# Attention over 64 tokens on eight cores: the tail with wider matmuls for pair 14, the last residual in PSUM, and smaller stores

## The edit

Pair 14's weighted sum uses a stationary operand of 64 queries instead of 32, so 32 matmuls instead of 64. The exponentials of pairs 14 and 15 are stored in plain query order. The residual of pair 15 is no longer copied to SBUF: the last addition reads it from PSUM (vr_banks). So the weighted sum of pair 13 goes to kq_banks (it was vr_banks) and that of pair 15 to score_banks (it was kq_banks). The tiles of pairs 10 to 14 are stored two tiles at a time.

```
+    WIDE = {LAST - 1}
+    SINGLE_STORES = range(LAST - 5, LAST)
...
-            banks = {LAST - 2: vr_banks, LAST: kq_banks}.get(q, ctx_banks)
+            banks = {LAST - 2: kq_banks, LAST: score_banks}.get(q, ctx_banks)
...
+        def flat_probs(q):
+            half = probs_t[q // 2 % P_RING][:, :, :, :, :].rearrange("p n u hp k -> p (n u hp k)")
+            return half[:, q % 2 * 1024:q % 2 * 1024 + 1024].rearrange("p (u hp q) -> p u hp q", u=2, hp=HP)
...
-                    if q % 2 == 1 and q < LAST:
+                    if q in SINGLE_STORES:
+                        store(2 * q, 2, finished, q + 1)
+                    elif q % 2 == 1 and q < LAST:
                         store(2 * q - 2, GT, finished, q + 1)
...
-            store(TILES - 4, 2, finished, LAST)
             store(TILES - 2, 1, last_finished, 1)
...
                 if q == LAST - 2:
-                    pe.wait_ge(vr_copied, PAIRS)
+                    pe.wait_ge(exped, LAST)
...
-                        for n in range(QB):
+                        for n in range(0, QB, 2 if q in WIDE else 1):
+                            to = slice(BLOCK * n, BLOCK * (n + 2) if q in WIDE else BLOCK * (n + 1))
+                            if q in DMA_PAIRS:
+                                stationary = probs_t[q // 2 % P_RING][:, n, 2 * q % GT + u, hp, :]
+                            else:
+                                stationary = flat_probs(q)[:, u, hp, to]
                             last = nc.tensor.matmul(
-                                ctx_of(q)[BLOCK * n:BLOCK * n + BLOCK, u].rearrange(
-                                    "p (j hp) e -> p j hp e", j=2)[:, :, hp, :],
-                                probs_t[q // 2 % P_RING][:, n, 2 * q % GT + u, hp, :],
-                                v_blocks[q % V_RING][:, u, n // 2, hp, :, :], start=True, stop=True)
+                                ctx_of(q)[to, u].rearrange("p (j hp) e -> p j hp e", j=2)[:, :, hp, :],
+                                stationary, v_blocks[q % V_RING][:, u, n // 2, hp, :, :], start=True, stop=True)
...
-                nc.scalar.activation(res_sb[q % R_RING][:, :, :], vr_psum(q)[:, :, F:2 * F],
-                                     ACT.Copy).then_inc(vr_copied, 1)
+                if q < LAST:
+                    last = nc.scalar.activation(res_sb[q % R_RING][:, :, :], vr_psum(q)[:, :, F:2 * F], ACT.Copy)
+                last.then_inc(vr_copied, 1)
...
-                        probs_t[q // 2 % P_RING][:, :, 2 * q % GT + u, :, :].rearrange("p n hp k -> p hp n k"),
-                        turn_psum(q)[:, 512 * u:512 * u + 512].rearrange("p (hp n k) -> p hp n k", hp=HP, n=QB),
+                        flat_probs(q)[:, u, :, :],
+                        turn_psum(q)[:, 512 * u:512 * u + 512].rearrange("p (hp q) -> p hp q", hp=HP),
...
-                nc.vector.tensor_tensor(out_sb[g % O_RING][:, 2 + u, :], res_sb[LAST % R_RING][:, u, :],
+                nc.vector.tensor_tensor(out_sb[g % O_RING][:, 2 + u, :], vr_psum(LAST)[:, u, F:2 * F],
```

More of the change, by code:

```diff
@@ L202, in _ @@
             for i in range(O_RING):
-                stores = len(range(i, groups, O_RING)) + (2 if (groups - 1) % O_RING == i else 0)
+                stores = sum(3 if g == groups - 1 else 2 if 2 * g in SINGLE_STORES else 1
+                             for g in range(i, groups, O_RING))
                 sp.wait_ge(stored[i], 16 * stores)
@@ L462, in copy_vr @@
                     for j in range(2):
-                        nc.scalar.activation(v_blocks[q % V_RING][64 * j:64 * j + 64, :, b, :, j, 0:ATT],
-                                             v[:, :, j, :, :], ACT.Copy)
-                nc.scalar.activation(res_sb[q % R_RING][:, :, :], vr_psum(q)[:, :, F:2 * F],
-                                     ACT.Copy).then_inc(vr_copied, 1)
+                        last = nc.scalar.activation(v_blocks[q % V_RING][64 * j:64 * j + 64, :, b, :, j, 0:ATT],
+                                                    v[:, :, j, :, :], ACT.Copy)
+                if q < LAST:
+                    last = nc.scalar.activation(res_sb[q % R_RING][:, :, :], vr_psum(q)[:, :, F:2 * F], ACT.Copy)
+                last.then_inc(vr_copied, 1)
             def exp(q):
```

## The computation

```
x: (512, 64, 128)   W_Q, W_K, W_V: (8, 128, 32)   W_res: (128, 256)   fp32
Q = einsum('bnd,hdk->bhnk', x, W_Q)    K, V likewise
attn = softmax(einsum('bhnk,bhmk->bhnm', Q, K) * 32**-0.5)
ctx = einsum('bhnm,bhmk->bhnk', attn, V), transposed and reshaped to (512, 64, 256)
return relu(ctx + x @ W_res)
```

## Where the time went without the edit

| | |
|---|---|
| median of 3 executions | 109.71 us (109.55 to 110.16) |
| profiled execution, own time | 108.76 us |
| its span, slowest core / all cores | 107.0 us / 106.3 to 107.0 us |
| PE (matmul) busy | 96.0 us, 90% |
| DVE (VectorE) busy | 77.8 us, 73% |
| ACT (ScalarE) busy | 77.5 us, 72% |
| POOL (GpSimd) busy | 58.2 us, 54% |
| mean granted TensorE clock of the cores | 0.978 to 0.989 |

### Its profile

How to read it: one execution, slowest core, us unless ns; L and a number is a source line. 1 busy time by engine, 2 the same in 40 slices (tenths; PEclk the granted TensorE clock), 3 DMA queues, 4 the chain that set the end, 5 groups by cost and what they waited for, 6 DMA issues and landing times.

```text
span 107.0 us, 5320 instructions; the slowest of 8 cores (106.3 to 107.0 us)
## 1 busy us (share of the span) xinstructions
PE 96.0 (90%) x2370; PEld 77.6 (72%) x2370; DVE 77.8 (73%) x101; ACT 77.5 (72%) x151; POOL 58.2 (54%) x92
## 2 busy tenths in 40 slices
PE   5999999999999999999999999999999999977100
PEld 2367697887988887878797878787878878867000
DVE  1535998988986979797979797979696736654730
ACT  4130677898987797969696969696979759796310
POOL 7008976591396198609870897079504952244400
PEclk9999999999999999999999999999999999999985
DMA  1889800084065217453655273466436452714991
GB/s 37 232 156 195 348 18 6 25 234 131 8 189 165 54 29 198 136 176 84 193 143 164 91 198 109 136 152 167 139 80 227 127 169 75 198 35 137 208 214 39
DMA packets 10135, 14.50 MB, mean 135 GB/s; under 512 B 2080, under 2 KB 6688, under 8 KB 9984
## 3 DMA queue, kind: packets, MB, share of 16 engines
q1 hardware_dynamic: 8480, 11.15, 37.6%
q0 software_dynamic: 1344, 2.76, 9.9%
q10 hardware_dynamic: 288, 0.26, 0.8%
HBM read 2.62 MB, written 4.19 MB: 64 GB/s over the span
## 4 chain that ended last, share of the span: by engine, by line
PE 90%; issue 3%; DVE 2%; ACT 1%
PE kq_banks L284 26%; PE vr_banks L284 21%; PE score_banks L321 19%; PE ctx_banks L381 14%; PE ctx_banks L391 5%; PE kq_banks L381 1%; PE vr_banks L381 1%; PE score_banks L364 1%; PE kq_banks L364 1%; DVE context_sb L593 1%; ACT qT L446 1%; DVE context_sb L606 0%; DVE out_sb L616 0%; ACT out_sb L494 0%; DVE zeros L637 0%
## 5 line engine op out<-in xcount | busy, mean ns | idle before, releaser
L463 ACT ACTIVATE v_blocks<-vr_banks 64x256 f32<-64x256 f32 x60 | 23.0, 383 | 10.6 <-PE vr_banks L284 9.5
L558 DVE TENSOR_REDUCE row_max<-score_banks 128x16 f32<-128x1024 f32 x16 | 19.6, 1223 | 11.6 <-PE score_banks L321 11.6
L251 POOL TENSOR_TENSOR out_sb<-res_sb,context_sb 128x512 f32<-128x512 f32 x15 | 19.2, 1282 | 14.7 <-DVE context_sb L593 14.7
L234 POOL TENSOR_TENSOR x_lo<-x_in,x_hi 128x256 fp32r<-128x256 f32 x15 | 11.0, 736 | 22.9 <-DVE x_hi L621 17.6
L321 PE MATMUL score_banks<-kT,qT 32*64 32x64 f32 x1024 | 22.2, 223 | 0.7 <-ACT qT L446 0.2
L169 POOL DMA_DIRECT2D probs_t<-probs x42 | 20.9, 505 | 3.2 <-ACT probs L474 3.2
L321 PEld LDWEIGHTS score_banks<-kT,qT 32*64 32x64 f32 x1024 | 17.8, 132 | 5.9 <-ACT qT L446 2.0
L284 PE MATMUL kq_banks<-x_hi,w_lo 128*128 128x256 f32 x60 | 19.7, 328 | 0.0
L381 PEld LDWEIGHTS ctx_banks<-v_blocks,probs_t 128*32 128x32 f32 x896 | 13.7, 110 | 6.0 <-issue 5.9
L582 DVE STREAM_TRANSPOSE turned<-shifted 128x1024 f32<-128x1024 f32 x14 | 17.4, 1246 | 0.5
L567 DVE TENSOR_TENSOR shifted<-score_banks,row_max 128x1024 f32<-128x1024 f32 x14 | 17.1, 1225 | 0.5
(11 more groups left out here) (61 smaller groups left out, 112.2 us busy)
## 6 DMA issues: line engine op xcount, KB each, us to landing
probs_t<-probs SPq DMA_DIRECT2D x70, 64.0 KB, 2.5
out<-out_sb SPq DMA_DIRECT2D x7, 512.0 KB, 4.2
probs_t<-probs POOLq DMA_DIRECT2D x42, 64.0 KB, 2.2
x_in<-x_t SPq DMA_DIRECT2D x1, 1024.0 KB, 11.8
x_in<-x_t SPq DMA_DIRECT2D x1, 512.0 KB, 9.1
w_in<-w_t SPq DMA_DIRECT2D x2, 128.0 KB, 3.1
x_in<-x_t SPq DMA_DIRECT2D x1, 256.0 KB, 4.9
w_in<-w_t SPq DMA_DIRECT2D x1, 256.0 KB, 7.0
```

What stands on the lines that cost most here:

```text
L234: nc.gpsimd.tensor_tensor(x_lo[:, c], x_in[:, c], x_hi[:, c].bitcast(fp32), ALU.subtract).then_inc(x_split, 1)
L251: nc.gpsimd.tensor_tensor(out_sb[i][:, u, :], res_sb[q % R_RING][:, :, :], context_sb[q % C_RING][:, :, :], ALU.add).then_inc(added, 1)
L463: nc.scalar.activation(v_blocks[q % V_RING][64 * j:64 * j + 64, :, b, :, j, 0:ATT], v[:, :, j, :, :], ACT.Copy)
L558: nc.vector.tensor_reduce(out=row_max[q % 2][:, :], in_=score_banks[:, :].rearrange("p (h k) -> p h k", k=N), axis=AX.X, op=ALU.max).then_ ...
```

## A guess before measuring

The prediction took a chain through PE, DVE, ACT and the last store to set the end in the last 13 us: 109.71 - 1.19 = 108.52 us, predicted as 108.5, 8 times in 10 between 107.7 and 109.3.

## Measured

Run time went down by 0.77%.

The kernel after took 108.74 us (median), the kernel before 109.56 us in the runs beside it; the ratio is 0.9923, with a 95% interval of 0.9895 to 0.9951. So the change makes it 0.8% faster, about 0.84 us. The profiled execution of the kernel before, 108.76 us, was quicker than its median; that of the kernel after took 108.61 us.

The account below looks back on a forecast made before the run.

Parts of the forecast that it names:

- The wait of 2.07 us before the last matmul: TensorE, slowest core, pair 15: a wait for code at a 256-instruction boundary, gone once 32 matmuls of pair 14 are dropped.
- Additions of 0.42 us: DVE's two last additions, pair 15: 0.42 us each with the residual from PSUM, where the first took 1.08.
- The chain gets 1.19 us shorter: Tail through PE, DVE, ACT and last store: DVE's second addition starts at 100.91 instead of 102.10, 1.19 us earlier.
- The wide blocks: Pair 14's sum on TensorE: may shorten its 1.14 us by up to half, counted only in the range.
- The change of banks: The other PSUM banks: expected to lie off the path, with no time counted.
- Those 1.19 us reach the end: End of the kernel: relu and last store follow as before, so 109.71 - 1.19 = 108.52 us.
- Smaller stores "should take little": Output stores at the end: they spread the traffic and take little from the store issued at 103.00.
- The rival: Ahead of pair 14: earlier stores delay PE's code, a gap of some 2 us moves there, 110.4 us; slower given 0.07.

## Looking back

### Why the prediction was nearly right in size and wrong in its cause

The main cause of the gain is the smaller stores, which suffice for all of it: with the tiles of pairs 10 to 13 stored two by two instead of four by four and nothing else changed, the kernel took 0.9927 of the time before (0.9896 to 0.9959), as the whole change did (0.9923, 0.9895 to 0.9951). In the kernel before, two stores of 512 KB waited for both of their pairs, so the DMA engines moved 10 GB/s from 96 to 98 us on core 0 and were full from 100 to 104 us at 212 to 214 GB/s. The last store of 128 KB, whenever it was issued (101.91 to 104.62 us), was followed by the end of the span at 106.3 to 107.0 us. With two tiles at a time 131 GB/s went out from 96 to 98 us, and the last store took 2.47 us in place of 3.57 in the mean of the cores. That this relief of the DMA engines is how the smaller stores gain is read from these rows, and it fits the run without pair 14's store, which took a further 0.7 us off (its last store took 2.54 us to the end, against 3.34). The rest of the change is not without worth by itself: with the large stores kept, it took 0.9948 of the time before (0.9912 to 0.9984). The two gains do not add, and their intervals overlap; in one profiled execution of each, the time from the start of pair 12 to the end fell by 1.36 us with the smaller stores alone, by 0.74 with all but them, and by 1.37 with both.

- **The wait of 2.07 us before the last matmul is for code and will go: it went, as forecast.** It stood at 1.52 to 3.17 us on all eight cores and is gone on all. With two warm-up matmuls fewer at the start of the program it was gone as well, and the gap ahead of pair 14 moved into pair 14's sum, so it hangs on the position in the instruction stream. The Trainium skill, "Runtime: NRT & Kernel Launch", section "Instruction fetch mechanics", says that instructions are refilled in blocks of 16 KiB, 256 instructions, and that crossing a boundary is mostly hidden. The traces agree with the block (18 packets, 0.29 MB in all, on the instruction queue, and 127 matmuls with their weight loads, 254 instructions, from one gap to the next) and not with "hidden" for this stretch. That the wait is for code is inferred from its place; no row shows the fetch that it waits for.
- **Additions of 0.42 us: right.** Both took 0.42 us with the residual in PSUM, where the first had taken 1.08 beside GpSimd; the first still runs beside GpSimd (101.02 us, within 100.56 to 101.82, on the slowest core). The Trainium skill, "GPSIMD Engine Reference", section "Specifications", lists GpSimd's SBUF interfaces as contended by VectorE instructions with two SBUF inputs; the addition has one such input now, and the trace agrees.
- **The chain gets 1.19 us shorter: right.** From the start of pair 14's sum to the issue of the last store it took 6.12 us in the mean of the cores before (5.47 to 7.12) and 4.89 after, 1.23 less. The wide blocks, which might have shortened pair 14 by up to half of 1.14 us, gave nothing of it by their own speed: 1.16 us for 32 matmuls against 1.14 for 64, and pair 15 started 0.16 us later behind pair 14. What they did was to shorten the program. The change of banks, held to be off the path, put a wait of some 0.2 us for ScalarE ahead of pair 13 on five of the eight cores; its share of the time was not measured.
- **Those 1.19 us reach the end, "with relu and last store behind it as before": this step failed.** With pair 14 put back in narrow blocks in the kernel after, the gap of 1.79 to 2.62 us returned on every core, and the time was 0.9918 of before (0.9886 to 0.9951), no slower than with the gap gone (0.9923). The last store was issued 0.54 us later in the mean and took 0.91 us less to end. Without the gap, the relu and the 256 KB store of pair 14 fall right ahead of the last two stores, and what the chain gains is given back in the DMA engines. With the large stores kept, only 0.57 us of these 1.19 reached the end (0.18 to 0.96).
- **Smaller stores "should take little" from the end: wrong in size.** By themselves they gave 0.73%, about 0.8 us, as much as the whole change. The sign was right, but they were counted as a side matter although the profile had it: the cores of the kernel before had last stores issued 2.7 us apart and ends only 0.7 us apart.
- **The rival, that the earlier stores delay the code ahead of pair 14, move a gap of some 2 us there and make it 110.4 us: did not come.** The gap ahead of pair 14 was 0.65 to 2.02 us before and 0.84 to 1.71 after.

So 108.5 us came near the 108.74 measured by a sum that held the wrong term, and that nearness is luck. What stays open is which part of the rest, the missing gap, the residual in PSUM or the lighter work of ScalarE, carries its 0.5%. One profiled execution points to the gap: with two warm-up matmuls fewer, which took it away and left the large stores, the time from the start of pair 12 to the end was 0.61 us shorter than before, against 0.74 with the whole rest. The total of that kernel was longer for another reason, a slower start, and cannot confirm it.

### What to carry to other kernels

When the last stores are issued at different times on the cores and all cores end together, look at the DMA share of the last microseconds before working on the chain of compute: here the end was set in good part by how much output was still to go. Store in pieces as soon as they are ready, above all where the DMA engines stand idle just before; and measure each part of a bundle alone, since a gap of 2 us in the chain of waits was worth nothing that could be measured here once the stores were smaller. A gap that the profile calls "issue", in front of an instruction that waits for nothing, can be a block of code that comes late. The sign for it here was that its place moved when four instructions were taken out 90 us earlier.

### What the runs showed of the hardware that was not expected

- With two of the eight warm-up matmuls at the start of TensorE's program left out, the kernel was 1.1% slower (1.0070 to 1.0149), though the gap before the last matmul was gone with them. On core 7 TensorE stood idle for 0.62 us, and the projections' matmuls took 0.28 us only from 14.15 us on, where they did from 7.03 before; on core 0 nothing was lost.
- Full DMA engines moved 212 to 214 GB/s on core 0 of the kernel before (100 to 104 us) and 344 GB/s in a window of 1 us of the kernel after (98 to 99 us, core 0). The busy share of the engines was 1.03 to 1.11 in both, so the share does not tell what they move. The other cores were moving data in both stretches (91 to 324 GB/s each from 98 to 99 us in the kernel after), so that alone does not explain the difference; it stays open.
- Matmuls with 64 stationary columns took somewhat more than twice as long each as those with 32: the next pair started 1.08 to 1.09 us after the first of 32 wide ones and 0.92 to 0.93 us after the first of 64 narrow ones, at a granted clock of 1.00 in both. Here wider blocks saved instructions and no time.
